# First batch: two or three groups of weight transposes behind each half unit instead of five or six behind a whole one

## The chip, the cores and the metric

The kernel runs on one core of a Trainium2 chip. The metric is the device time of one execution in microseconds; the number given for a kernel is the median of several runs. TensorE does the matrix products, VectorE and ScalarE the elementwise work, GpSimd a few reductions and DMA issues, SyncE DMA issues only. Each engine runs its own list of instructions in order and waits on semaphores that the others raise.

## The reference

Eight images of 768 channels and 32 x 32 positions pass two residual layers. The first normalises x in 32 groups, makes q, k and v with a 1x1 convolution, and runs an attention of 12 heads in which the scores are products of variances (of v and of k over the 64 channels of a head); the output goes through a second 1x1 convolution and is added to x. The second normalises again, shifts each channel by a whole number of positions, smooths it with a 3x3 kernel, and adds the result. Cut to the core:

```
qkv = x_flat @ W_qkv.T                       # x_flat: normalised x, (B, N, C); q is not used
var_v, var_k = var(v, ddof=1), var(k, ddof=1)
attn = softmax(var_v @ var_k^T * hd ** -0.5)
x = x + (attn @ v) @ W_proj.T + b_proj
x = x + conv3x3_per_channel(shift(groupnorm(x)))
```

## The kernel before

The batches run one after the other, and each has a phase A (the first key/value units), a span over six head pairs (p = 0 to 5, eight position tiles m each) and an end (the projection). Layer 1 of a batch is woven into the span of the next.

**Units.** A key/value unit `u` (`kv_unit`) multiplies the normalised x of two position tiles with the k and v weights of one head pair. Each position tile is a half of 18 matmuls: six channel blocks, three products each, since x and the weights are held as a high and a low float16 part (`h_sp`, `wkv_hi`, `wkv_lo`). Units go to two PSUM banks in turn. VectorE takes the statistics of a finished unit (`kv_stats`, L890), ScalarE then evicts v (`v_evict`, L696). Unit u waits for both of unit u-2. Phase A holds units 0 to 5: 0 to 3 are head pair 0, 4 and 5 the first half of pair 1.

**Weights, first batch only.** The weights come from memory untransposed. In units of their own, here called groups (`w_unit`), TensorE transposes three 128x128 blocks of a row of weights into one PSUM bank (`transpose_weights`, L1562), ScalarE writes the high float16 part (`weight_first`, L804), and VectorE the low one (`weight_second`, L1253). There are 36 groups: 0 to 23 for k and v (`WKU` is 24), 24 to 35 for the projection. Groups 0 to 3 come ahead of phase A (`W_FIRST`); `W_SIDE` says how many of the other 32 go behind each unit, through the function `beside_a` that each engine's `phase_a` calls as `beside`. The groups use banks 2 to 5 in turn, so group w may be transposed only when the low part of group w-4 is done:

```
bank = ps[:, 2 + u % 4, 0:3 * P]...           # w_unit
pe.wait_ge(s_wlo, w - 3)                      # beside_a on TensorE
```

VectorE's `beside_a` also makes, behind units 0 and 1, two maxima over the untransposed projection weights (`weights_max`, L1219), and behind unit 2 the scale of that matrix (`weights_scale`, L1262 to L1265, and `proj_f`, L1339).

**What comes behind.** When unit 3 has its statistics, VectorE makes the variances of head pair 0 (`variances`, L897 to L906); TensorE transposes them between the halves of unit 4 (`a_transpose`, L1407), VectorE copies the result (`a_out`, L913), SyncE writes it to memory (`a_write`, L448) and broadcasts two rows to all partitions (`a_broadcast`, L457). GpSimd waits until 24 groups are transposed, issues the six second loads of x (L633, into the room of the k and v weights), and then reduces k's maximum (`k_reduce`, L577). ScalarE's exponentials (L712) need the broadcast and `k_scales`; the weighing (`weigh`, L1439) needs the exponentials. Units 6 and 7 come first in the span.

Of the kernel before, what the change touches and what calls it, by code (L numbers as in the profile page):

```python
# [38 lines left out]
def gn_attention_displace(nc, x, w_qkv, w_proj, b_proj, offset, out):  # L39
    B, C, H, W = x.shape  # L40
    N = H * W
    CT = C // P
# [16 lines left out]
    UQ = MT // 2  # L59
# [25 lines left out]
    with ctx:  # L85
        def sb(name, shape, dt=F32):
            return ctx.enter_context(nc.sbuf_tensor(name, shape, dt))
# [18 lines left out]
        bt = sb("bt", [P, (NA_RING + 3) * N])  # L106
# [38 lines left out]
        def small(parts, *shape):  # L145
            n = 1
            for k in shape:
                n *= k
            v = bt[0:parts, cut_at[0]:cut_at[0] + n]
            cut_at[0] += n  # L150
            if len(shape) == 2:
                v = v.rearrange("p (a b) -> p a b", b=shape[1])
            return v
# [9 lines left out]
        wmax = [small(P, 3), small(P, 2)]  # L163
# [189 lines left out]
        WKU = KV // P * CT // 3  # L353
        THIRD = KV // P * C // 3
        W_FIRST = 4
        W_SIDE = (6, 6, 5, 5, 5, 5)
        Y_POOL = (1, 4)

        def w_row(q, kind):
# [3 lines left out]
        def w_beside(u):  # L363
            lo = W_FIRST + sum(W_SIDE[:u])
            return range(lo, lo + W_SIDE[u])

# [65 lines left out]
        def group_spread_y(dve, b):  # L432
            k = "y"
            g = gs[k]
            nc.vector.tensor_scalar(gout[k][:, :, 1], gd[k][:, :], 0.0, g[:, 1:2], ALU.mult, ALU.add)
            dve.wait_ge(s_pow[k], b + 1)
            nc.vector.tensor_scalar(gout[k][:, :, 0], gd[k][:, :], 0.0, g[:, 4:5], ALU.mult, ALU.add).then_inc(s_gout[k], 1)
# [227 lines left out]
        def _(act):  # L665
# [25 lines left out]
            def v_evict(b, u):  # L691

                q, g = divmod(u, UQ)
                act.wait_ge(s_bn, b * NU + u + 1)
                src = ps[:, kv_bank[u % 2], :].rearrange("p (m c) -> p m c", m=2)
                nc.scalar.activation(v_sb[:, q, 2 * g:2 * g + 2, :], src[:, :, 0:P], ACT.Copy, scale=V_DOWN).then_inc(s_vev, 1)  # L696
# [56 lines left out]

            def phase_a(b, beside=None):
                for u in range(UA):
                    v_evict(b, u)
                    if beside is not None:
                        beside(u)

            def span(b, l1, with_next, beside=None):  # L760
                later = l1 is not None
# [95 lines left out]
        def _(dve):  # L857
# [25 lines left out]
            def kv_stats(b, u):  # L883

                q, g = divmod(u, UQ)
                dve.wait_ge(s_kv, b * NU + u + 1)
                for m in (0, 1):
                    for c in range(4):
                        lo = m * 2 * P + c * HD
                        ins = nc.vector.bn_stats(st[:, 2 * g + m, c, :], ps[:, kv_bank[u % 2], lo:lo + HD])  # L890
                ins.then_inc(s_bn, 1)

            def variances(b, q):

                n = b * 4 * NP + 4 * q
                dve.wait_ge(s_bn, b * NU + (q + 1) * UQ)
                nc.vector.tensor_tensor(dm[:, :, :], st[:, :, :, 1], st[:, :, :, 4], ALU.subtract).then_inc(s_ach, 1)  # L897
                nc.vector.tensor_tensor(s2[:, :, :], st[:, :, :, 2], st[:, :, :, 5], ALU.add).then_inc(s_ach, 1)
                dve.wait_ge(s_ach, n + 1)
                nc.vector.tensor_tensor(sq[:, :, :], dm[:, :, :], dm[:, :, :], ALU.mult).then_inc(s_ach, 1)  # L900
                dve.wait_ge(s_ach, n + 3)
                nc.vector.scalar_tensor_tensor(m2[:, :, :].rearrange("p g m -> p m g"), sq[:, :, :], HD / 4.0, s2[:, :, :],
                                               ALU.mult, ALU.add).then_inc(s_ach, 1)
                dve.wait_ge(s_ach, n + 4)
                nc.vector.tensor_scalar(av[:, :, :], m2[:, 0:2, :], var_f[:, 0:1], None, ALU.mult)
                nc.vector.tensor_reduce(kmx[:, :], m2[:, 2:4, :], AX_X, ALU.max).then_inc(s_kmx, 1)  # L906

            def a_out(b, q, later):

                dve.wait_ge(s_ktp, b * NP + q + 1)  # L910
                if later or q:
                    dve.wait_ge(s_arow, (b * NP + q) * 16)
                nc.vector.tensor_copy(at[:, :], ps_at).then_inc(s_at, 1)  # L913
# [163 lines left out]
            def phase_a(b, l1, with_next, beside=None):  # L1077
                staged = l1 is not None and with_next
                for u in range(UA):
                    kv_stats(b, u)  # L1080
                    if l1 is not None:
                        if u == 1:
                            group_var(dve, "y", l1)
                        if u == 2:
                            group_spread_y(dve, l1)
                    if staged and u <= 2:
                        staged_stats(b + 1, u)
                    if beside is not None:
                        beside(u)
                    if u == UQ - 1:  # L1090
                        variances(b, 0)
                        a_out(b, 0, l1 is not None)
                        if l1 is not None:
                            masks_y(l1)
                            gn(l1, 0, g_t)
                    if u == UQ:
                        k_scales(b, 0)
                    if staged and u >= UQ:
                        staged_stats(b + 1, u - 1)
# [110 lines left out]
            def first():  # L1210
                n = [0]
# [6 lines left out]
                def weights_max(q, dst, src):  # L1218
                    nc.vector.tensor_reduce(dst, src, AX_X, ALU.max, apply_absolute_value=True).then_inc(s_wmax, 1)  # L1219
# [111 lines left out]

                def beside_a(u):

                    if u <= 1:
                        dve.wait_ge(s_wp_in, 16)
                        weights_max(4, wmax[1][:, u:u + 1], bt[:, u * CT * C // 2:(u + 1) * CT * C // 2])
                    if u == 2:
                        weights_scale(1)
                        link(nc.vector.tensor_scalar(proj_f[:, :], inv[:, 0:1], inv[:, 1:2], 1.0 / (H_UP * V_DOWN), ALU.mult, ALU.mult))  # L1339
                    for w in w_beside(u):  # L1340
                        weight_second(w)
# [34 lines left out]
        def _(pe):  # L1376
            def kv_unit(b, u, later, halves=(0, 1)):

                q, g = divmod(u, UQ)
                if halves[0] == 1:  # L1380
                    pass
                elif u >= 2:
                    pe.wait_ge(s_bn, b * NU + u - 1)
                    pe.wait_ge(s_vev, b * NU + u - 1)
                elif later:
                    pe.wait_ge(s_x1, b * PU - 5 + u)
                else:
                    pe.wait_ge(s_wlo, W_FIRST)
                if not later and halves[0] == 0 and u == UQ:
                    pe.wait_ge(s_wlo, 2 * W_FIRST)  # L1390
                for half in halves:
                    m = 2 * g + half
                    for k in range(CT):
                        if u == 0 and half == 0:
                            pe.wait_ge(s_hlo, b * CT + k + 1)
                        for n, (hp, wpart) in enumerate(((0, 0), (0, 1), (1, 0))):
                            last = nc.tensor.matmul(ps[:, kv_bank[u % 2], half * 2 * P:(half + 1) * 2 * P],  # L1397
                                                    h_sp[:, k, hp, m * P:(m + 1) * P],
                                                    wkv[wpart][:, k, q * 2 * P:(q + 1) * 2 * P],
                                                    start=(k == 0 and n == 0), stop=(k == CT - 1 and n == 2))  # L1400
                if halves[-1] == 1:
                    last.then_inc(s_kv, 1)

            def a_transpose(b, q):

                pe.wait_ge(s_kmx, b * NP + q + 1)
                nc.tensor.transpose(ps_at, av[:, :, :].rearrange("p s m -> p (s m)"), ident[:, :]).then_inc(s_ktp, 1)  # L1407
# [51 lines left out]

            def phase_a(b, later, beside=None):  # L1460
                for u in range(UA):
                    if u == UQ:
                        kv_unit(b, u, later, (0,))
                        a_transpose(b, 0)
                        kv_unit(b, u, later, (1,))
                    else:
                        kv_unit(b, u, later)
                    if beside is not None:
                        beside(u)

            def span(b, later):
                for p in range(NP):
# [163 lines left out]
```

## Time and profile before

| | us |
|---|---|
| median of 3 runs | 2051.96 |
| lowest and highest | 2048.73, 2055.91 |
| the profiled execution's own time | 2052.81 |
| its span, first to last instruction | 2051.1 |
| busy: TensorE / VectorE / ScalarE / GpSimd | 1977.6 / 1721.8 / 1207.1 / 271.0 |

The profile is one execution taken by the hardware's profiler. All times of rows are counted from the start of the span. A busy share is a mean over stages with different limits; which engine ends a stage is read from the chain of waits, which goes back from the last instruction to what released each one. Phase A of the first batch lies between 38.60 and 92.24 us.

### The profile page before, as it was taken

Reading aid. Unit: us, or ns where it says so; the run is one execution under the profiler, and the core shown is the slowest. Engines: PE = TensorE matmul, PEld = TensorE weight load, DVE = VectorE, ACT = ScalarE, POOL = GpSimd, SP = SyncE. Lnnn points to the kernel's source line nnn. Section 1 sums busy time; section 2 is a strip of 40 time slices with the busy share of each in tenths; the row PEclk is TensorE's granted clock in tenths of the full one; section 3 lists DMA queues with packets and bytes.
Section 4 is the critical chain, followed back from the end, with each engine's and each line's share of the span. In section 5 each row is a group of like instructions: output and inputs, shape, how many; then the busy total and the mean of one; then the engine's idle time right before and its main releaser. Section 6 shows DMA issues by size and latency. Waiting matters only on the chain.

```text
span 2051.1 us, 33578 instructions
## 1 busy us (share of the span) xinstructions
PE 1977.6 (96%) x12736; PEld 1113.4 (54%) x12736; DVE 1721.8 (84%) x3647; ACT 1207.1 (59%) x1322; POOL 271.0 (13%) x324
## 2 busy tenths in 40 slices
PE   5899999999999999999999999999999999999997
PEld 4656437553566536664375634756356553755443
DVE  7598777998689977899869997899868997589967
ACT  3466734677357762777627773477636777177820
POOL 2000001121011110111001210111101211011121
PEclk9999999999999999999999999999999999999998
DMA  8211312446234452445524472254523454144515
GB/s 327 83 53 48 118 65 74 135 145 176 83 113 156 127 166 70 130 132 171 159 63 125 136 196 92 82 146 136 166 83 125 145 163 117 44 129 119 155 42 184
DMA packets 110193, 255.19 MB, mean 124 GB/s; under 512 B 47312, under 2 KB 48080, under 8 KB 110032
## 3 DMA queue, kind: packets, MB, share of 16 engines
q0 software_dynamic: 31968, 116.41, 19.8%
q1 hardware_dynamic: 72016, 114.62, 18.1%
q10 hardware_dynamic: 6048, 22.02, 3.2%
q8 instruction: 100, 1.64, 0.3%
q14 instruction: 61, 0.50, 0.1%
HBM read 172.93 MB, written 79.73 MB: 123 GB/s over the span
## 4 chain that ended last, share of the span: by engine, by line
PE 69%; DVE 15%; DMA 6%; issue 5%; ACT 4%; SPq 1%; ACTq 0%; POOL 0%; DVEq 0%; POOLq 0%
PE ps L1397 28%; PE ps L1439 20%; PE ps L1454 17%; DVE bt L938 5%; DVE st L890 3%; ACT ring L712 3%; DMA a_sb<-a_rows 3%; PE ps L1414 2%; DMA a_rows<-at 2%; DMA xv<-in_L_conv_W_qkv 1%; DVE bt L1061 1%; DVE bt L1058 1%; DMA dt_sb<-d_sb 1%; DVE xv L1071 1%; DVE xv L1074 1%
## 5 line engine op out<-in xcount | busy, mean ns | idle before, releaser
L712 ACT ACTIVATE ring<-a_sb,coef 128x1024 f32<-128x1024 f32 x768 | 817.9, 1137 | 30.6 <-DMA a_sb<-a_rows 13.5
L1397 PE MATMUL ps<-wkv_hi,h_sp 128*128 128x256 f16 x4608 | 773.2, 274 | 11.0 <-DVE wkv_lo L1253 10.7
L1439 PE MATMUL ps<-ring,xv 128*64 128x512 f32 x3072 | 690.0, 598 | 15.8 <-ACT ring L712 14.4
L1397 PE MATMUL ps<-wkv_lo,h_sp 128*128 128x256 f16 x2304 | 630.0, 273 | 0.0
L938 DVE TENSOR_TENSOR bt<-bt,ring 128x1024 f32<-128x1024 f32 x512 | 597.0, 1213 | 2.9 <-ACT ring L712 1.7
L1397 PEld LDWEIGHTS ps<-wkv_hi,h_sp 128*128 128x128 f16 x4608 | 452.3, 98 | 91.7 <-issue 26.8
L1439 PEld LDWEIGHTS ps<-ring,xv 128*64 128x64 f32 x3072 | 210.0, 137 | 433.8 <-issue 392.8
L696 ACT ACTIVATE xv<-ps 128x256 f32<-128x256 f32 x192 | 72.5, 382 | 574.5 <-DVE st L890 573.6
L1454 PE MATMUL ps<-xv,wp_hi 128*128 128x512 f16 x1152 | 349.0, 379 | 3.2 <-DVE xv L1180 1.8
L890 DVE BATCH_NORM_STATS2 st<-ps 128x6 f32<-128x64 f32 x1536 | 217.2, 211 | 97.9 <-PE ps L1397 97.1
L1397 PEld LDWEIGHTS ps<-wkv_lo,h_sp 128*128 128x128 f16 x2304 | 226.1, 98 | 27.3
L1454 PE MATMUL ps<-xv,wp_lo 128*128 128x512 f16 x576 | 218.4, 379 | 0.0
L1454 PEld LDWEIGHTS ps<-xv,wp_hi 128*128 128x128 f16 x1152 | 112.7, 98 | 163.4 <-issue 26.2
L1180 DVE SCALAR_TENSOR_TENSOR xv<-ps,proj_f,xv 128x512 f32<-128x512 f32 x96 | 70.8, 740 | 86.8 <-PE ps L1454 82.2
L938 DVE TENSOR_TENSOR bt<-ring 128x1024 f32<-128x1024 f32 x96 | 113.3, 1219 | 33.0 <-ACT ring L712 29.6
L561 POOL DMA_INDIRECT bt<-shift_rows,first_i x42 | 72.4, 1724 | 177.3 <-DMA shift_rows<-bt 177.3
L577 POOL PARTITION_ALL_REDUCE kall<-kmx x48 | 44.0, 917 | 352.3 <-DVE kmx L906 352.3
L1454 PEld LDWEIGHTS ps<-xv,wp_lo 128*128 128x128 f16 x576 | 56.3, 98 | 63.0
L596 POOL DMA_DIRECT2D out<-xv x42 | 40.1, 956 | 355.3 <-DVE xv L1074 345.1
L738 ACT ACTIVATE xv<-bt 128x1024 f16<-128x1024 f32 x48 | 50.3, 1048 | 43.5 <-DVE bt L962 22.2
L752 ACT ACTIVATE xv<-bt,taps 128x1024 f32<-128x1024 f32 x42 | 48.0, 1142 | 30.1 <-DVE bt L1061 30.1
L859 DVE BATCH_NORM_STATS2 bst_y<-xv 128x6 f32<-128x512 f32 x96 | 64.9, 683 | 0.0
(174 smaller groups left out, 1362.9 us busy)
## 6 DMA issues: line engine op xcount, KB each, us to landing
a_sb<-a_rows SPq DMA_DIRECT2D x96, 512.0 KB, 4.9
out<-xv POOLq DMA_DIRECT2D x84, 512.0 KB, 5.3
xv<-in_x POOLq DMA_DIRECT2D x48, 512.0 KB, 3.6
h_sp<-in_x ACTq DMA_DIRECT2D x42, 512.0 KB, 5.5
shift_rows<-bt POOLq DMA_DIRECT2D x42, 512.0 KB, 3.3
bt<-r_rows SPq DMA_DIRECT2D x80, 256.0 KB, 4.1
bt<-in_x SPq DMA_DIRECT2D x24, 512.0 KB, 9.8
shift_rows<-ring SPq DMA_DIRECT2D x12, 528.0 KB, 15.4
```

The costliest lines, as they stand in the source:

```text
L561: nc.gpsimd.indirect_dma_start(dst, None, shift_rows[t].rearrange("c r -> (c r)").unsqueeze(0), bass.IndirectOffsetOnAxis(first_i[:, t:t + ...
L696: nc.scalar.activation(v_sb[:, q, 2 * g:2 * g + 2, :], src[:, :, 0:P], ACT.Copy, scale=V_DOWN).then_inc(s_vev, 1)
L712: nc.scalar.activation(ring_of(p, s, m), a_sb[:, h % 4, :], ACT.Exp, scale=coef[:, h, m:m + 1]).then_inc(s_exp, 1)
L738: nc.scalar.activation(o_sp[:, p, 0, :], r_t, ACT.Copy).then_inc(s_ohi, 1)
L752: nc.scalar.activation(x1[:, t, :], t_t, ACT.Copy, scale=taps[:, t, 0, 1:2]).then_inc(s_tapx, 1)
L859: nc.vector.bn_stats(bst[k][:, t, j, :], src[:, t, j * HALF:(j + 1) * HALF]).then_inc(s_bst[k], 1)
L890: ins = nc.vector.bn_stats(st[:, 2 * g + m, c, :], ps[:, kv_bank[u % 2], lo:lo + HD])
L938: nc.vector.tensor_tensor(acc_of(p, s), one, ring_of(p, s, m), ALU.add).then_inc(s_acc, 1)
L1180: nc.vector.scalar_tensor_tensor(cut, ps[:, pj_bank[u % 6], :], proj_f[:, 0:1], cut, ALU.mult, ALU.add).then_inc(s_x1, 1)
L1397: last = nc.tensor.matmul(ps[:, kv_bank[u % 2], half * 2 * P:(half + 1) * 2 * P], h_sp[:, k, hp, m * P:(m + 1) * P], wkv[wpart][:, k, q * ...
L1439: last = nc.tensor.matmul(ps[s * HD:(s + 1) * HD, o_bank[p % 2] + j, :], v_sb[:, p, m, s * HD:(s + 1) * HD], ring_of(p, s, m)[:, j * HALF: ...
L1454: last = nc.tensor.matmul(ps[:, pj_bank[u % 6], :], wp[wpart][:, k, t * P:(t + 1) * P], o_sp[:, k, op, j * HALF:(j + 1) * HALF], start=(k ...
```

## The change

The table `W_SIDE` has one entry for each half unit now: three groups behind each of the first eight halves, two behind each of the last four. On TensorE a half unit is followed by its groups, in the first batch only. VectorE takes the low parts behind a first half ahead of the unit's statistics, and those behind a second half after them (after the variances in unit 3). ScalarE writes all high parts of a unit ahead of its eviction. The maxima stay behind the statistics of units 0 and 1, the scale behind those of unit 2. GpSimd's program is as it was: the second loads of x still wait for 24 groups. The pieces below are the table, `phase_a` of ScalarE, `phase_a` of VectorE, `beside_a` of VectorE and `phase_a` of TensorE; a maximum's half of the weights is now numbered by `u // 2`.

```
-        W_SIDE = (6, 6, 5, 5, 5, 5)
+        W_SIDE = (3, 3, 3, 3, 3, 3, 3, 3, 2, 2, 2, 2)
...
             def phase_a(b, beside=None):
                 for u in range(UA):
+                    if beside is not None:
+                        beside(2 * u)
+                        beside(2 * u + 1)
                     v_evict(b, u)
-                    if beside is not None:
-                        beside(u)
...
             def phase_a(b, l1, with_next, beside=None):
                 for u in range(UA):
+                    if beside is not None:
+                        beside(2 * u)
                     kv_stats(b, u)
...
-                    if beside is not None:
-                        beside(u)
+                    if beside is not None and u != UQ - 1:
+                        beside(2 * u + 1)
                     if u == UQ - 1:
                         variances(b, 0)
+                        if beside is not None:
+                            beside(2 * u + 1)
                         a_out(b, 0, l1 is not None)
...
                 def beside_a(u):
-                    if u <= 1:
+                    if u in (1, 3):
                         dve.wait_ge(s_wp_in, 16)
...
+                        n = u // 2
...
-                    if u == 2:
+                    if u == 5:
                         weights_scale(1)
...
             def phase_a(b, later, beside=None):
                 for u in range(UA):
-                    if u == UQ:
+                    if u == UQ or beside is not None:
                         kv_unit(b, u, later, (0,))
-                        a_transpose(b, 0)
+                        if beside is not None:
+                            beside(2 * u)
+                        if u == UQ:
+                            a_transpose(b, 0)
                         kv_unit(b, u, later, (1,))
+                        if beside is not None:
+                            beside(2 * u + 1)
                     else:
                         kv_unit(b, u, later)
-                    if beside is not None:
-                        beside(u)
```

VectorE before, behind the last step of the preparation and up to unit 2 (`st<-ps` are a unit's statistics, `bt<-bt` a maximum, `wkv_lo<-ps` low parts):

```order
L1294 TENSOR_SCALAR var_f<-var_f 128x1
L890 BN_STATS st<-ps 128x6 x8
L1219 TENSOR_REDUCE bt<-bt 128x1
L1253 SCALAR_TENSOR_TENSOR wkv_lo<-ps,scale,wkv_hi 128x3x128 x6
L890 BN_STATS st<-ps 128x6 x8
```

The same place now:

```order
L1299 TENSOR_SCALAR var_f<-var_f 128x1
L1258 SCALAR_TENSOR_TENSOR wkv_lo<-ps,scale,wkv_hi 128x3x128 x3
L891 BN_STATS st<-ps 128x6 x8
L1224 TENSOR_REDUCE bt<-bt 128x1
L1258 SCALAR_TENSOR_TENSOR wkv_lo<-ps,scale,wkv_hi 128x3x128 x6
```

Three low parts have moved ahead of unit 0's statistics, and the row of six behind a maximum is now three of one half and three of the next.

TensorE before, from the end of unit 0 to the start of unit 1 (`ps<-ident` are transposes, three a group):

```order
L1397 MATMUL ps<-wkv_lo,h_sp 128x256
L1397 MATMUL ps<-wkv_hi,h_sp 128x256
L1562 MATMUL ps<-ident,xv 128x128 x18
L1397 MATMUL ps<-wkv_hi,h_sp 128x256
L1397 MATMUL ps<-wkv_lo,h_sp 128x256
```

TensorE now, from the end of unit 0's first half to the start of its second:

```order
L1403 MATMUL ps<-wkv_lo,h_sp 128x256
L1403 MATMUL ps<-wkv_hi,h_sp 128x256
L1571 MATMUL ps<-ident,xv 128x128 x9
L1403 MATMUL ps<-wkv_hi,h_sp 128x256
L1403 MATMUL ps<-wkv_lo,h_sp 128x256
```

The row of six groups behind a unit has become a row of three behind each half.

VectorE before, behind the statistics of unit 3 (`dm` to `kmx` are the variances, `at<-ps` the copy for the attention rows):

```order
L890 BN_STATS st<-ps 128x6 x8
L1253 SCALAR_TENSOR_TENSOR wkv_lo<-ps,scale,wkv_hi 128x3x128 x3
L1253 SCALAR_TENSOR_TENSOR wp_lo<-ps,scale,wp_hi 128x3x128 x2
L897 TENSOR_TENSOR dm<-st 128x32
...
L906 TENSOR_REDUCE kmx<-m 128x2
L913 COPY at<-ps 16x128
```

The same place now:

```order
L891 BN_STATS st<-ps 128x6 x8
L898 TENSOR_TENSOR dm<-st 128x32
...
L907 TENSOR_REDUCE kmx<-m 128x2
L1258 SCALAR_TENSOR_TENSOR wp_lo<-ps,scale,wp_hi 128x3x128 x3
L914 COPY at<-ps 16x128
```

The variances stand right behind the statistics now, and three low parts between them and the copy.

## Rows read from the trace of the kernel before

**Rows 1.** The page, part 4: the chain that ended last, shares by engine.

```profile
PE 69%; DVE 15%; DMA 6%; issue 5%; ACT 4%; SPq 1%; ACTq 0%; POOL 0%; DVEq 0%; POOLq 0%
```

**Rows 2.** The chain of waits in order of time: start us, us, what.

```profile
38.60 6.05 PE ps L1397 x36
...
44.74 1.15 DVE st L890 x8
45.89 2.45 DVE bt L1219
...
49.02 0.52 PE ps L1562 x3
...
69.67 3.94 PE ps L1397 x36
...
79.42 0.28 PE ps L1407
...
92.24 7.86 PE ps L1397 x72
100.10 7.02 PE ps L1439 x32
```

**Rows 3.** Busy us in phase A: TensorE, loads, VectorE, ScalarE, GpSimd; granted clock; DMA share.

```profile
38.60:92.24 53.64, 41.00 (x315) 34.61 (x316) 30.01 (x95) 17.29 (x37) 4.20 (x8) 0.94 0.33 115
```

**Rows 4.** TensorE's waits, 44 to 93 us: us in total, times, longest.

```profile
PE ps L1562 <- DVE wkv_lo L1253: 9.2, 4, 3.1
PE ps L1562 <- DVE wp_lo L1253: 2.9, 2, 1.5
```

**Rows 5.** The same by microsecond; the clock stands third last, GB/s last.

```profile
49.00:50.00 1.00, 0.98 (x6) 0.78 (x7) 1.00 (x3) 0.43 (x1) 0.00 (x0) 0.71 0.00 0
50.00:51.00 1.00, 1.00 (x6) 0.75 (x6) 0.97 (x2) 0.70 (x2) 0.00 (x0) 0.50 0.00 0
...
52.00:53.00 1.00, 1.00 (x7) 0.74 (x6) 0.00 (x0) 0.00 (x0) 0.00 (x0) 0.58 0.00 0
...
76.00:77.00 1.00, 0.62 (x6) 0.59 (x7) 1.00 (x3) 1.00 (x4) 1.00 (x3) 1.00 0.43 94
...
90.00:91.00 1.00, 0.22 (x3) 0.00 (x0) 0.09 (x1) 0.87 (x3) 0.00 (x0) 1.00 0.09 37
```

**Rows 6.** Timeline, TensorE and VectorE: start, us, what [idle before <-releaser].

```profile
44.47 1.47 PE L1562 MATMUL ps<-ident,xv 128*128 128x128 f32 x12
49.02 1.40 PE L1562 MATMUL ps<-ident,xv 128*128 128x128 f32 x6 [3.07 <-DVE wkv_lo L1253]
...
76.38 0.55 PE L1562 MATMUL ps<-ident,bt 128*128 128x128 f32 x3 [1.47 <-DVE wkv_lo L1253]
...
48.26 3.42 DVE L1253 SCALAR_TENSOR_TENSOR wkv_lo<-ps,scale,wkv_hi 128x384 f16<-128x384 f32 x6
...
67.32 0.13 DVE L1262 TENSOR_REDUCE inv<-bt 128x1 f32<-128x2 f32 x1
...
67.87 0.21 DVE L1339 TENSOR_SCALAR proj_f<-inv 128x1 f32<-128x1 f32 x1
...
78.34 0.21 DVE L897 TENSOR_TENSOR dm<-st 128x32 f32<-128x32 f32 x1
...
79.20 0.16 DVE L906 TENSOR_REDUCE kmx<-m 128x2 f32<-128x16 f32 x1
```

**Rows 7.** Timeline: the six loads, the attention rows' write and broadcast, the exponentials.

```profile
74.90 3.48 POOL L633 DMA_DIRECT2D xv<-in_x  x6 [15.17 <-PE ps L1562]
...
80.04 0.34 SPq L448 DMA_DIRECT2D a_rows<-at  x1
...
85.26 1.67 SPq L457 DMA_DIRECT2D a_sb<-a_rows  x2
...
92.75 8.41 ACT L712 ACTIVATE ring<-a_sb,coef 128x1024 f32<-128x1024 f32 x8
```

**Rows 8.** DMA issues, 79 to 81 us: KB each, us to landing.

```profile
a_rows<-at SPq DMA_DIRECT2D x1, 8.0 KB, 5.2
```

More of the change, by code:

```diff
@@ L1332, in beside_a @@
                 def beside_a(u):
-                    if u <= 1:
+                    if u in (1, 3):
                         dve.wait_ge(s_wp_in, 16)
-                        weights_max(4, wmax[1][:, u:u + 1], bt[:, u * CT * C // 2:(u + 1) * CT * C // 2])
-                    if u == 2:
+                        n = u // 2
+                        weights_max(4, wmax[1][:, n:n + 1], bt[:, n * CT * C // 2:(n + 1) * CT * C // 2])
+                    if u == 5:
                         weights_scale(1)
```

## The prediction

> **What bounds the kernel now.** The page first: 69% of the chain that ended last runs over TensorE and 15% over VectorE [rows 1]. The change touches only the first batch's opening, so I took the chain there next [rows 2]. From 38.60 to 92.24 us TensorE forms the first six key/value units (36 matmuls each, L1397) and transposes 32 groups of weights (three 128x128 transposes each, L1562, one PSUM bank per group). The reader is to see that the chain leaves TensorE after each unit: statistics on VectorE (L890), in the first two units a maximum over the projection weights (L1219), then a low weight part (L1253), and only then three transposes and the next unit. The reason is the ring of four banks: group w may be transposed only when VectorE has taken the low part of group w-4, so a row of six groups stalls after four. The 53.64 us hold 41.00 us of busy TensorE, hence 12.64 us idle [rows 3]; the waits name the low parts for 9.2 + 2.9 = 12.1 us of it [rows 4]. The longest gap, 3.07 us, is also followed by a granted clock of 0.50 (1.2 GHz) until 52.8 [rows 5, 6]. After 92.24 the chain is TensorE back to back [rows 2], so what is taken out before 92.24 moves the whole rest forward, provided the first exponentials are ready as early.
>
> **What the work costs without waits.** Unit 0 takes 6.05 us (its first matmuls run at half pace, and it keeps that), a unit at full clock 3.94 us, a half of one 1.97 [rows 2]. Twelve transposes take 1.47 us, one alone 0.27, so the pace is (1.47 - 0.27)/11 = 0.109 us each, 0.327 a group [rows 6]; 32 groups are 10.47. The small transpose between the halves of unit 4 is 0.28 [rows 2]. Sum: 6.05 + 5 x 3.94 + 10.47 + 0.28 = 36.50 us. The opening takes 53.64, so 17.14 us of waiting and slow clock can go at most.
>
> **The change, part by part.**
>
> 1. *Groups spread over half units.* Nothing is added or removed on any engine: 32 groups, 32 high parts on ScalarE, 32 low parts and two maxima on VectorE. Two or three groups now follow each half, and a half's 1.97 us lies between one row of groups and the next. VectorE needs per unit 6 low parts at 3.42 us and statistics 1.15 [rows 2, 6], 4.6 us; TensorE needs 3.94 + 6 x 0.327 = 5.9. So VectorE keeps pace where it does nothing else, and the stalls before units 1 to 6 go, but for the next two points.
>
> 2. *The maxima.* They stand after the statistics of units 0 and 1, ahead of low parts 7 to 9 and 13 to 15. The chain from the end of unit 0 (44.65) over statistics, maximum and one low part to the next transpose (49.02) is 4.37 us [rows 2], and it now runs beside TensorE. In it TensorE has three groups, a half and one group more: 0.98 + 1.97 + 0.33 = 3.28 us. Group 11 (and 17, a unit later) therefore waits 4.37 - 3.28 = 1.09, and the next group another 0.56 - 0.33 = 0.23 (a low part's pace is 0.56: six in 3.42 with the last at 0.61 [rows 6]). Two stalls of 1.32 are 2.64 us. Bounds: 0, if the low part comes just in time, and 2 x 3.07, the wait that stands there now [rows 6]. I take 2.64, since every piece of it has a row.
>
> 3. *Scale and variances.* After unit 2 VectorE makes the projection's scale (67.32 to 68.08, 0.8 us), after unit 3 six small operations (78.34 to 79.36, 1.0) [rows 6]. The groups behind the next half need a low part at 0.1 + 1.15 + 0.8 + 0.61 + 0.14 = 2.8 us after unit 2's end, and 3.0 after unit 3's; TensorE is there at 3.28. They are hidden with 0.3 to 0.5 us to spare; without that cover each would cost up to its 1.0 us. Taken at 0, with 0 to 2.0 kept for the range.
>
> 4. *The eviction of v behind the high parts on ScalarE.* What is queued behind the six high parts of a unit is now its eviction; unit u+2 waits for that, more than a whole unit (5.9 us) later. 0.
>
> 5. *The clock.* In the trace of before the idle spell of 3.07 us was followed by a clock of 0.50; the one of 1.47 us that ended at 76.38 was not, the clock there is 1.00 [rows 5, 6]. The longest idle now is 1.09 us, so I keep 1.00 from unit 0's middle on. The Trainium skill, "TensorE: Matmul & The Clock Gate", section "A second HAM failure mode: psum-queue depth-cycling", speaks against this change: frequent micro-idling between matmul groups that cycle through PSUM banks lets the clock swing between its two levels. By that rule the two new stalls could each bring a slow stretch back, and the time would be the second rival's below; by the rows it is not.
>
> 6. *x's second loads and what follows.* GpSimd issues six loads of 512 KB when 24 groups are transposed, before at 74.90 [rows 7]. Now group 23 ends about 14.0 us before unit 6 (five halves, 12 groups, the small transpose), at 63.8. The same queue then holds the reduction of k's maximum, free of the loads 3.5 us later, at 67.4; the variances that it waits for come at about 68.5. SyncE's write of the attention rows (8 KB) is issued at about 70.5 (before 80.04) and took 5.2 us while the loads ran; the broadcast went out at 85.26, 10.36 us after the first load. With the loads at the same rate that is 63.9 + 10.4 = 74.3, and the traffic that ended 5.7 us later, by 91 [rows 5, 7, 8], ends by 80.0. TensorE reaches the first weighing 7.86 us [rows 2] behind unit 6's start, at 85.7. Eight exponentials take 8.41 us [rows 7] and the eighth is needed 5.27 us into the weighing (three quarters of 7.02), so they must begin by 82.6. They can begin at 80.0. Cost 0, with 2.6 us to spare; if the cover is gone, every us later is a us lost.
>
> **Sum.** 36.50 + 2.64 = 39.14 us, so unit 6 starts at 77.74 in place of 92.24: **14.5 us** less. The rest of the program is the same code with the same waits and moves forward with it. The profiled execution's own time is 2052.81 (span 2051.1), which gives 2038.3; it stands 0.85 us above the median of the runs, 2051.96, so the forecast is **2037.5 us**, 0.7% less.
>
> **The rivals.**
>
> *A larger gain.* Group 11 finds its low part, since the stall is a difference of 4.37 and 3.28 us and small shifts decide: up to 2.6 us more, 2034.9. For it: the modelled ends of the transposes. Against it: VectorE does nothing but this chain there.
>
> *The clock falls in the new stalls.* The slow stretch in before is some 3.4 us long (0.6 us of the slice from 49 to 50, two whole ones, 0.8 of that from 52 to 53) and costs half of that, 1.7 [rows 5]. Two of them: 2040.9. The gap of 1.47 us that left the clock at 1.00 speaks against it. The Trainium skill's page named in point 5 is what speaks for it.
>
> *VectorE falls behind, or the broadcast comes late.* If points 2 and 3 come at their upper ends, 6.1 - 2.6 + 2.0 = 5.5 us less is gained: 2043.0. A broadcast that lands 4 us after 82.6 gives 2041.5. For it: the loads now run beside denser work, and the write of the rows waited for them before.
>
> *The gain is given back.* The change does what it says on TensorE, but the first weighing starts no earlier, since the attention rows come when they did: TensorE then waits at the first weighing and the time is 2052. Against it: statistics of unit 3, the small transpose and the loads all come 10 us earlier, and nothing else is in the queues [rows 8].
>
> *Slower.* The short stalls come so often that the clock stays at 0.50 through the whole opening. Place: units 0 to 5. Price: the work at full clock after unit 0's first half is about 36.5 - 4.1 = 32.4 us, and doubles; the stalls vanish in it. The opening would be 36.5 + 32.4 = 68.9 us, 15.3 above the 53.64 of today: 2067. It decides from the point where about 29 us of the opening run at 0.50 (half of that is the 14.5 gained). Against it: with the longer gaps of today the clock is 0.94 over the opening [rows 3].
>
> **How the numbers follow.** Forecast 0.64; larger gain 0.10; clock 0.09; VectorE or broadcast 0.09; given back 0.06; slower 0.02. The runs of before spread from 2048.73 to 2055.91, 3.2 below and 3.9 above their median. Low end: the larger gain less that spread, 2034.9 - 3.2 = 2031.7, taken as 2032. High end: the clock rival and the spread, 2040.9 + 3.9 = 2044.8, which also takes in 2043.0: 2045. What is left out is the given-back and the slower case and the outer part of the spread. A measurement of this kernel can tell about 0.3%, 6.2 us, from no change: the bound is 2045.8. Faster: 0.64 + 0.10 + 0.09 + 0.07 of the third rival's 0.09 = 0.90; same: 0.02 + 0.06 = 0.08; slower 0.02.
>
> **What would show it.** In the chain of the changed kernel unit 6 starts near 77.7; the only TensorE waits on low parts between 44 and 78 are two of about 1.1 us (and two of 0.2) behind the first halves of units 1 and 2; the granted clock is 1.00 from there on; busy TensorE over the opening falls to some 36.5 us of 39. The six loads start near 63.9, the first exponential near 80, and the first weighing near 85.7 without a wait. A wait of the weighing on ScalarE, a clock of 0.50 after 44 us, or a VectorE row that runs without idle through the opening would make the prediction wrong.

## The result and the profile after

The changed kernel takes 2037.0 us (median of five runs, 2036.07 to 2040.55), the kernel before 2051.96 on the same chip; the ratio is 0.9931 with a 95% interval of 0.9907 to 0.9955. That is 15 us less, and clear of the 0.3% that can be told here. The profiled execution took 2037.14 us, its span 2035.4, against 2052.81 and 2051.1.

The chain of waits over phase A (start us, us, what; TensorE's units are L1403 now, its transposes L1571, VectorE's statistics L891 and maxima L1224), which answers to [rows 2]:

```profile
38.93 4.02 PE ps L1403 x18
42.95 1.27 PE ps L1571 x9
44.22 1.98 PE ps L1403 x18
46.20 0.02 issue
46.23 1.15 DVE st L891 x8
47.38 2.45 DVE bt L1224
49.83 0.54 DVE wkv_lo L1258
50.36 0.14 issue
50.50 0.52 PE ps L1571 x3
51.02 0.01 issue
51.02 0.52 PE ps L1571 x3
51.54 1.98 PE ps L1403 x18
...
58.86 1.96 PE ps L1403 x18
60.82 0.98 PE ps L1571 x9
61.81 1.97 PE ps L1403 x18
...
78.29 7.86 PE ps L1403 x72
86.15 7.02 PE ps L1445 x32
```

The chain leaves TensorE only twice more, behind units 0 and 1, each time over a maximum; from 58.86 us on it is halves of 1.97 us and groups without a break. The busy time of the stretch and TensorE's waits in it answer to [rows 3] and [rows 4]:

```profile
38.93:78.29 39.36, 37.28 (x315) 33.09 (x316) 29.67 (x92) 17.34 (x36) 4.22 (x8) 1.00 0.40 142
```

```profile
PE ps L1571 <- DVE wkv_lo L1258: 2.1, 2, 1.0
```

Phase A has shrunk from 53.64 to 39.36 us, its idle TensorE from 12.64 to 2.1, and the granted clock is 1.00 where it was 0.94. (In both traces the clock's row reads 1.00 from the start, although unit 0's first half runs at half pace, 4.02 us for 1.97; for the same pace the trace of e11 below reads 0.50. The row is thus to be read from unit 0's middle on.) What follows the units, in the timeline, answers to [rows 7]:

```profile
64.75 3.50 POOL L633 DMA_DIRECT2D xv<-in_x  x6 [7.09 <-PE ps L1571]
...
70.78 0.34 SPq L448 DMA_DIRECT2D a_rows<-at  x1
75.23 0.81 SPq L457 DMA_DIRECT2D a_sb<-a_rows  x2
...
79.21 8.54 ACT L712 ACTIVATE ring<-a_sb,coef 128x1024 f32<-128x1024 f32 x8
```

The loads, the write and the broadcast have all moved forward, and the exponentials begin 6.9 us ahead of the weighing at 86.15; TensorE waits for none of them.

Whether the rest only moved can be read from SyncE's writes of attention rows, 48 of them, six a batch. The second and the last, first of the kernel before, then of the changed one:

```profile
113.42 0.32 SPq L448 DMA_DIRECT2D a_rows<-at  x1
...
1927.21 0.51 SPq L448 DMA_DIRECT2D a_rows<-at  x1
```

```profile
99.48 0.32 SPq L448 DMA_DIRECT2D a_rows<-at  x1
...
1912.20 0.32 SPq L448 DMA_DIRECT2D a_rows<-at  x1
```

The lead is 13.94 us at the second and 15.01 at the last; in between it wanders from 13.3 to 15.1. So the opening made 14 us of it, and the last 1.7 us of the span's 15.7 come from later batches, in which the change touches nothing; the table below shows how far these scatter.

### The profile page after: what moved, and what is told of

Read it like the earlier page. It is cut to its first block, busy times and chain, and to the rows that moved or that the text cites. A ratio compares the mean times of both kernels' runs of the same rounds, so it can differ in the third digit from the quotient of the medians.

```text
span 2035.4 us, 33578 instructions
## 1 busy us (share of the span) xinstructions
PE 1972.4 (97%) x12736; PEld 1111.3 (55%) x12736; DVE 1721.7 (85%) x3647; ACT 1208.1 (59%) x1322; POOL 272.3 (13%) x324
## 4 chain that ended last, share of the span: by engine, by line
PE 84%; DMA 6%; DVE 5%; ACT 2%; issue 2%; SPq 0%; ACTq 0%; POOL 0%; DVEq 0%; POOLq 0%
PE ps L1403 35%; PE ps L1445 26%; PE ps L1460 17%; PE ps L1420 3%; DMA a_sb<-a_rows 2%; DMA a_rows<-at 2%; ACT ring L712 2%; DVE bt L939 1%; DVE st L891 1%; DMA xv<-in_L_conv_W_qkv 1%; DMA dt_sb<-d_sb 0%; PE ps L1413 0%; PE ps L1571 0%; PE ps L1506 0%; DVE bst_x L860 0%
## 5 line engine op out<-in xcount | busy, mean ns | idle before, releaser
L1403 PE MATMUL ps<-wkv_hi,h_sp 128*128 128x256 f16 x4608 | 771.8, 273 | 11.0 <-DVE wkv_lo L1258 10.7
L1403 PE MATMUL ps<-wkv_lo,h_sp 128*128 128x256 f16 x2304 | 628.9, 273 | 0.0
L1403 PEld LDWEIGHTS ps<-wkv_hi,h_sp 128*128 128x128 f16 x4608 | 451.6, 98 | 90.8 <-issue 26.8
L891 DVE BATCH_NORM_STATS2 st<-ps 128x6 f32<-128x64 f32 x1536 | 217.9, 214 | 80.5 <-PE ps L1403 79.5
L1403 PEld LDWEIGHTS ps<-wkv_lo,h_sp 128*128 128x128 f16 x2304 | 225.8, 98 | 26.6
```

## The experiments

Most are read in the trace, since the opening's length varies by less than a microsecond (39.36 and 38.47 in two traces of the change) and the time by 2 us and more. The columns are unit 0's start, unit 6's start, the stretch between and its granted clock, then the stretch from the second to the last write of attention rows, which no edit is meant to change, and the time with the number of runs.

| kernel | unit 0 | unit 6 | length, us | clock | writes 2 to 48, us | time, us (runs) |
|---|---|---|---|---|---|---|
| before | 38.60 | 92.24 | 53.64 | 0.94 | 1813.8 | 2051.96 (5) |
| the change | 38.93 | 78.29 | 39.36 | 1.00 | 1812.7 | 2037.0 (5) |
| e1, groups behind whole units | 38.53 | 90.55 | 52.02 | 0.93 | 1815.3 | 2052.24 (1) |
| e2, low parts behind the statistics | 39.43 | 86.16 | 46.73 | 1.00 | 1818.4 | 2051.14 (1) |
| e3, maxima early | 39.20 | 75.56 | 36.36 | 1.00 | 1816.6 | 2039.34 (1) |
| e4, maxima twice | 39.27 | 87.26 | 47.99 | 0.93 | 1814.0 | 2047.43 (1) |
| e5, before with five banks | 38.75 | 88.95 | 50.20 | 0.90 | 1815.7 | 2051.59 (1) |
| e6, more loads | 39.19 | 79.19 | 40.00 | 1.00 | 1819.8 | 2045.79 (1) |
| e7, maxima early, TensorE warm | 38.74 | 74.03 | 35.29 | 1.00 | 1821.1 | 2037.78 (5) |
| e8, the change again | 38.78 | 77.25 | 38.47 | 1.00 | 1812.6 | 2038.77 (6) |
| e9, e3 timed | 39.30 | 75.52 | 36.22 | 1.00 | 1814.3 | 2036.64 (5) |
| e10, e7 again | 38.83 | 74.11 | 35.28 | 1.00 | 1819.0 | 2038.53 (6) |
| e11, transposes earlier | 38.73 | 75.15 | 36.42 | 0.94 | 1819.0 | 2038.50 (5) |
| e12, 16 transposes | 38.57 | 73.87 | 35.30 | 1.00 | 1814.1 | 2036.78 (5) |

The last column is not the measure of e1 to e6: e2's one run shows 1.6 us less than the kernel before beside it (2052.73), though its opening is 6.9 us shorter.

### e1: the groups back behind whole units

```
-        W_SIDE = (3, 3, 3, 3, 3, 3, 3, 3, 2, 2, 2, 2)
+        W_SIDE = (0, 6, 0, 6, 0, 5, 0, 5, 0, 5, 0, 5)
```

> The new code with the groups put back behind whole units (6, 6, 5, 5, 5, 5), so that only the order on ScalarE (high parts ahead of the eviction) and VectorE (variances of unit 3 ahead of its last low parts) is left of the change. Theory (the half units that lie between rows of groups bring the gain): unit 6 starts near 89.7 us, 2 to 3 us earlier than the 92.24 of before, since in units 3 to 5 the high parts no longer wait for the eviction behind the statistics; the gaps of about 3 us behind units 0 and 1 and the clock of 0.50 after them are back. Rival (the order on the two engines brings the gain): unit 6 near 78. Rival (the order brings nothing): near 92.

Unit 6 starts at 90.55. TensorE's gaps, start and length of what ended them:

```profile
49.89 1.04 PE L1571 MATMUL ps<-ident,xv 128*128 128x128 f32 x6 [3.06 <-DVE wkv_lo L1258]
...
60.84 1.25 PE L1571 MATMUL ps<-ident,xv 128*128 128x128 f32 x6 [3.00 <-DVE wkv_lo L1258]
...
70.15 0.52 PE L1571 MATMUL ps<-ident,xv 128*128 128x128 f32 x3 [1.36 <-DVE wkv_lo L1258]
...
77.43 0.55 PE L1571 MATMUL ps<-ident,bt 128*128 128x128 f32 x3 [1.52 <-DVE wkv_lo L1258]
...
83.77 0.55 PE L1571 MATMUL ps<-ident,bt 128*128 128x128 f32 x3 [0.45 <-DVE wp_lo L1258]
...
90.01 0.55 PE L1571 MATMUL ps<-ident,bt 128*128 128x128 f32 x3 [0.45 <-DVE wp_lo L1258]
```

The two long gaps stand as they did; those behind units 4 and 5 have gone from 1.47 to 0.45, since the high parts no longer wait for the eviction. The order on ScalarE and VectorE by itself is thus worth 1.6 us of the opening, a little less than expected (its gaps give 2.3; unit 0, which takes 7.00 us here in place of 6.05, takes some back), and the spread over half units the rest.

### e2: the new order on TensorE and ScalarE, low parts behind the statistics

```
-                    if beside is not None:
-                        beside(2 * u)
                     kv_stats(b, u)
...
+                    if beside is not None:
+                        beside(2 * u)
+                        if u != UQ - 1:
+                            beside(2 * u + 1)
```

> The change on TensorE and ScalarE, but VectorE takes all low parts of a unit behind its statistics, as before. Theory (a group waits for the low part four groups back, and VectorE must have taken it while TensorE works on a half): behind each of the second halves of units 0 to 3 TensorE waits about 1.8 us for the first low part behind the statistics (1.15 + 0.6 and two hand-overs), and about 0.9 us behind the first halves of units 1 and 2 for the maximum; unit 6 starts near 85, half of the gain is lost. Rival (TensorE's order alone is enough): unit 6 near 78.3.

Unit 6 starts at 86.16, the opening takes 46.73 us. TensorE waits six times:

```profile
49.01 1.04 PE L1571 MATMUL ps<-ident,xv 128*128 128x128 f32 x6 [1.59 <-DVE wkv_lo L1258]
...
53.04 1.04 PE L1571 MATMUL ps<-ident,xv 128*128 128x128 f32 x6 [0.69 <-DVE wkv_lo L1258]
...
74.50 1.07 PE L1571 MATMUL ps<-ident,bt 128*128 128x128 f32 x6 [1.43 <-DVE wkv_lo L1258]
```

Four waits of 1.4 to 1.6 us stand behind second halves and two of 0.7 behind first ones, 7.5 us in all. The new order on TensorE and ScalarE brings half of the gain; the other half needs VectorE to take the low parts of a first half before the unit's statistics.

### e3 and e9: the maxima early

```
-                    if u in (1, 3):
-                        dve.wait_ge(s_wp_in, 16)
-                        n = u // 2
-                        weights_max(4, wmax[1][:, n:n + 1], bt[:, n * CT * C // 2:(n + 1) * CT * C // 2])
...
+                dve.wait_ge(s_wp_in, 16)
+                for i in (0, 1):
+                    weights_max(4, wmax[1][:, i:i + 1], bt[:, i * CT * C // 2:(i + 1) * CT * C // 2])
                 phase_a(0, None, True, beside_a)
```

> The change, with the two maxima over the projection weights ahead of unit 0's low parts, where VectorE stood idle for 5.1 us. Theory (the two gaps of 1.03 us and their second waits of 0.2 us come from the maxima): no TensorE wait on a low part is left, unit 6 starts near 75.8 us in place of 78.29, the span is 2.4 us shorter. Rival (the gaps come from the statistics and the ring alone): unit 6 stays near 78.3.

Unit 6 starts at 75.56. The stretch's busy time:

```profile
39.20:75.56 36.36, 36.36 (x315) 33.04 (x316) 29.83 (x92) 17.01 (x36) 4.22 (x8) 1.00 0.43 148
```

TensorE is busy for the whole of it, with no wait on a low part. So the two gaps that the change leaves were the maxima, and what remains, 36.36 us, is the work, unit 0's slow first half included. VectorE makes both in the 5.1 us in which it had stood idle. Its one time was 2039.34 us, though, over the change's. Timed beside the change:

> The change itself once more, beside the next two kernels on one chip. It says how far a time can be told from another here: 2037 us with single runs some 2 us to either side, and eight batches of which the later seven differ from trace to trace by 1 to 3 us each way.

> The kernel with the maxima early again, timed: its opening was 2.7 us shorter than the change's in the trace, its one time 2.2 us longer. Theory (what the opening saves stays saved; the later batches scatter on their own): median 2.7 us under the change's, near 2034.5. Rival (something in the later batches gives it back): as the change or slower, 2037 or more.

The change took 2038.77 us there (ratio to before 0.9926, 0.9914 to 0.9938), the maxima early 2036.64 (0.9913, 0.9901 to 0.9926): 2.1 us less where 2.7 were expected. The opening's gain is shown; in the time the intervals overlap. It is the version that I would keep.

### e4: each maximum made twice

```
+                        for again in (0, 1):
+                            weights_max(4, wmax[1][:, n:n + 1], bt[:, n * CT * C // 2:(n + 1) * CT * C // 2])
+                            dve.wait_ge(s_wmax, 4 + 2 * n + again)
```

> The change, with each of the two maxima made twice, so that the two gaps of 1.03 us grow by 2.45 us to about 3.5. Theory: unit 6 starts 4.9 us later by the gaps, and each gap, now as long as the 3.07 us of before, is followed by a clock of 0.50 for about 3 us, 1.7 us each: near 86.5. Rival (the clock does not follow the length of the gap): near 83.2, clock 1.00.

Unit 6 starts at 87.26. The first gap, and the busy time by stretches around it (the clock stands third last):

```profile
53.93 1.12 PE L1573 MATMUL ps<-ident,xv 128*128 128x128 f32 x6 [3.75 <-DVE wkv_lo L1258]
```

```profile
53.00:55.00 2.00, 1.06 (x7) 0.84 (x8) 1.96 (x5) 0.52 (x1) 0.00 (x0) 0.94 0.00 0
55.00:57.00 2.00, 2.00 (x12) 1.40 (x10) 1.41 (x3) 0.64 (x2) 0.00 (x0) 0.50 0.00 0
```

Both gaps grew to 3.75 us, and the clock of 0.50 is back behind each. Of the 8.6 us that the opening grew, 5.4 are the gaps and the rest the clock. Only the length of the two gaps was changed, so it is their shortness that kept the clock at 1.00 in the change.

### e5: five banks and the order of before

```
-            bank = ps[:, 2 + u % 4, 0:3 * P].rearrange("p (q c) -> p q c", c=P)
+            bank = ps[:, 2 + u % 5, 0:3 * P].rearrange("p (q c) -> p q c", c=P)
...
-                    pe.wait_ge(s_wlo, w - 3)
+                    pe.wait_ge(s_wlo, max(w - 4, 1))
```

> The kernel before, its order untouched, with five PSUM banks for the groups in place of four (group w waits for the low part of group w-5). Theory (the ring is what binds the rows of groups): rows of five pass without a wait, so the gaps behind units 2 to 5 (1.5 to 1.6 us each) go, and only the sixth group behind units 0 and 1 waits, for about 2.9 us; unit 6 starts near 82.6 in place of 92.24. Rival (VectorE and ScalarE bind, not the ring): near 92.

Unit 6 starts at 88.95, not near 82.6: the opening is 3.4 us shorter than before, where 9.6 were expected. The waits behind the units went as expected: rows of five groups run through, and 5.4 us behind units 0 and 1 are left. But the wait at the small transpose has grown from 0.53 to 2.21 us, and the clock took much of the gain back:

```profile
49.92 0.52 PE L1562 MATMUL ps<-ident,xv 128*128 128x128 f32 x3 [2.74 <-DVE wkv_lo L1253]
...
77.84 0.28 PE L1407 MATMUL ps<-ident,av 128*16 128x128 f32 x1 [2.21 <-DVE kmx L906]
```

```profile
50.44 5.61 PE ps L1397 x36
...
60.86 5.60 PE ps L1397 x36
...
78.12 3.42 PE ps L1397 x18
```

```profile
79.00:80.00 1.00, 1.00 (x6) 0.74 (x5) 0.00 (x0) 0.00 (x0) 0.00 (x0) 0.50 0.98 389
```

Two units of 5.6 us and a half of 3.42 stand where 3.94 and 1.97 do at full clock, 4.8 us in all; the kernel before loses 2.1 in its two slow units (5.19 and 4.82). Unit 0 took 6.81 us for 6.05 as well. That the ring binds the rows of groups is shown, since only the number of banks was changed; my expectation left out the small transpose, and that gaps of 2.2 to 2.7 us can cost the clock as well.

### e6: the second loads twice

```
                 pool.wait_ge(s_wt, WKU)
+                for t in range(CT):
+                    pool.dma_start(x_copy[t], x_t[0, :, t, :]).then_inc(s_xcopy, 16)
                 for t in range(CT):
                     pool.dma_start(x1[:, t, :], x_t[0, :, t, :]).then_inc(s_x1in[t], 16)
```

> The change, with six more loads of x (512 KB each, into memory, read by nobody) ahead of the six second loads on GpSimd's queue. Theory (the write of the attention rows lands behind the loads, and the broadcast had 2 to 3 us to spare): the write lands about 10 us later, near 85, the broadcast ends near 90, the first exponential starts near 89 in place of 79.21, and TensorE waits 5 to 6 us at the first weighing; unit 6 itself stays near 78.3. Rival (the loads do not hold the rows up): first exponential and first weighing as with the change, 79.2 and 86.2.

The first two exponentials, and the chain over the write, the broadcast and the weighing:

```profile
85.57 1.15 ACT L716 ACTIVATE ring<-a_sb,coef 128x1024 f32<-128x1024 f32 x1 [5.35 <-DMA a_sb<-a_rows]
88.06 7.39 ACT L716 ACTIVATE ring<-a_sb,coef 128x1024 f32<-128x1024 f32 x7 [1.35 <-DMA a_sb<-a_rows]
```

```profile
71.67 6.66 DMA a_rows<-at
...
78.72 9.32 DMA a_sb<-a_rows
...
89.36 8.76 PE ps L1449 x32
```

The weighing starts 3.2 us later than the change's 86.15 and takes 8.76 us in place of 7.02, 5.0 us in all. That is near the 5 to 6 expected, but only 2.3 us of it is TensorE waiting for an exponential; unit 6 started 0.9 later for reasons of unit 0, and the 1.7 more in the weighing are the clock, which falls to 0.50 behind the wait. The last three loads land 17.8 us after their issue (the wait, the clock third last, the loads):

```profile
PE ps L1449 <- ACT ring L716: 2.3, 1, 2.3
90.00:92.00 2.00, 2.00 (x8) 0.58 (x6) 1.71 (x2) 2.00 (x3) 0.00 (x0) 0.50 0.04 8
xv<-in_x POOLq DMA_DIRECT2D x3, 512.0 KB, 17.8
```

The way there was another, too. The write landed after 6.66 us, at 78.33, with those loads still to land at about 89; it was the broadcast that took 9.32 us beside them in place of 4.7. The Trainium skill, "DMA: Bandwidth & Descriptors", section "Issuing engines are not separate DMA queues", says that transfers from different engines run on the same 16 DMA engines and interleave; the 6.66 us agree with that, and not with a write that stands behind the loads.

### e7, e10, e11 and e12: TensorE warm ahead of unit 0

```
+        WARM = 18
...
+                pe.wait_ge(s_hlo, 4)
+                for i in range(WARM):
+                    nc.tensor.transpose(ps[:, 1, 0:P], ident[:, :], ident[:, :])
                 phase_a(0, False, beside_a)
```

> The change with the maxima early, and 18 more transposes of the identity on TensorE ahead of unit 0, while it waits for the weights (their result is read by nobody). Theory (unit 0's first half takes 4.0 us, not 2.0, since TensorE stood idle before it): unit 0 runs its first half in about 2.0 us, unit 6 starts near 73.6, 4.7 us ahead of the change, and the time is near 2032.5. Rival (the first half is slow for another reason): unit 6 near 75.8 as with the maxima early alone, the time near 2034.6.

The opening takes 35.29 us, 1.1 less than e3's, and unit 6 starts at 74.03: unit 0's first half takes 2.2 us and no longer 4.0, but the early maxima, ending at 44.04, now hold TensorE up by 0.38 us. The time was 2037.78 us (0.9933, 0.9918 to 0.9947), no better than the change's, though the second attention write came 4.2 us earlier. From the second to the last write the trace took 1821.1 us, the change's 1812.7, before 1813.8. Three more kernels were run on that:

> The kernel with the maxima early and 18 transposes ahead of unit 0, timed beside the change on one chip. In the trace its first span is 4.2 us ahead of the change's, its median was 0.8 us behind. Theory (the later batches scatter on their own): median near 2033, 4 us under the change's. Rival (given back later): 2037 or more.

> The maxima early and the 18 additional transposes, but run as soon as TensorE comes to them (near 28 us), so that it stands idle again before unit 0: TensorE's list of instructions is as long as in the warm kernel, its opening is as with the maxima early alone (first half 4.0 us, unit 6 near 75.6). Theory (the later batches scatter on their own): time as with the maxima early, near 2036.6. Rival (the longer list of TensorE costs the later batches about 4 us): near 2040, with the wait of 1.5 us on VectorE's sums in the fourth batch that both traces of the warm kernel show.

> The warm kernel with 16 additional transposes in place of 18, so that its opening is the same to about 0.2 us and its list 4 instructions shorter. Theory (the later batches scatter on their own): near 2034, 2 to 3 us under the maxima early. Rival (something that hangs on the opening's new timing costs the later batches 4 us): as the warm kernel, near 2038.5, with the same wait in the fourth batch.

e10 took 2038.53 us (0.9922, 0.9909 to 0.9935), e11 2038.50 (0.9920, 0.9907 to 0.9934), e12 2036.78 (0.9917, 0.9901 to 0.9932). From the second to the last write: 1819.0, 1819.0 and 1814.1 us in their traces. In the fourth batch all of them show a wait of TensorE that neither the change nor e9 has; e10's, in us, times, longest:

```profile
PE ps L1420 <- DVE bt L940: 1.5, 1, 1.5
```

e7 and e11 have the same 1.5, e12 1.1. It comes with the additional instructions on TensorE's list, whether they warm it (e7, e10) or not (e11). It does not make the difference, though: the change has a wait of this size on the same line in its last batch (1.46 us at 1836.9), where e7, e10 and e11 have 0.3 and e12 none. And the stretch is as long without additional transposes, 1818.4 us in e2 and 1819.8 in e6.

Two things vary with the length of this stretch from trace to trace. TensorE's idle time in it is 23.0 us in the change, 23.1 in e2 and 28.9 in e7, and the clock of 0.50, which comes behind single waits, costs 1.7, 10.2 and 5.1 us. Without both, the 14 stretches are all 1785 to 1789 us long. So the 8.4 us by which e7's stretch is longer than the change's are idle time (5.9) and slow clock (3.4), to within a microsecond. Why the waits grow stays open, as does what delays VectorE in the fourth batch: e12, with nearly the same list as e7, has its opening and later batches only 1.4 us longer than the change's, and its five runs spread from 2032.18 to 2041.17. What is shown is that 1 us more in the opening can't be found again in the time of this kernel.

e11 settles one thing more. Its transposes end at 32 us, TensorE then stands idle for 6.63 us, and unit 0's first half takes 4.02 us again, at a granted clock of 0.50; where they end 0.3 to 0.7 us before unit 0 it takes 2.2 (e7), 2.7 (e10) and 2.0 (e12). So it is the idle spell right before unit 0 that makes its first half slow.

## Why the prediction was right, point by point

*The work.* Without waits 36.50 us were forecast, from unit 0, full units, groups and small transpose; e3, which has nothing else left, took 36.36. The sum of the opening, 39.14, came out at 39.36. Unit 0 gave 4.02 + 1.98 = 6.00 for 6.05; its first three groups took 1.27 us for 0.98, because the half pace lasted into them; nine transposes later on took 0.98 as counted; the small transpose cost 0.11 of the 0.28. That the sum is off by only 0.2 us is in part these two misses with opposite signs.

*The maxima.* The term of 2 x 1.32 us was made of the chain's 4.37 us and TensorE's 3.28. Measured are waits of 1.03 each for the 1.09, and the second group's delay behind them. e3 shows that they are the maxima's, and e4 what they cost when they grow.

*Scale, variances, eviction.* Taken at nothing, and no wait of TensorE stands there. The variances' cover held with three low parts behind them.

*The low parts ahead of the statistics.* The prediction counted VectorE's 4.6 us per unit against TensorE's 5.9 and said that it keeps pace. That holds only by the order: e2, with the same 4.6 us, waits 7.5 us. The point was right in its result and too short in its reason, since not the load of VectorE but the place of each low part in its list decides.

*The clock.* From unit 0's middle on it stayed at 1.00 as forecast; the rival in which short gaps pull it down fell. In the openings six gaps of 0.7 to 1.6 us left it at 1.00 (e2), while those of 2.2 us and more cost it (e5, e1, e4). The Trainium skill, "TensorE: Matmul & The Clock Gate", section "A second HAM failure mode: psum-queue depth-cycling", describes a kernel in which frequent micro-idling between groups of matmuls makes the clock swing between its two levels. The gaps of the change and of e2 do not bear that out.

*The broadcast.* Loads at 64.75 (forecast 63.9), write at 70.78 (70.5), broadcast out at 75.23 (74.3), exponentials at 79.21 (80.0), weighing at 86.15 (85.7). The spare time of some 2.6 us was not tested at its edge; e6 shows that the cost sets in when six more loads run. The reason that the forecast leaned on, a write and broadcast that end a fixed time after the loads, was wrong where e6 tests it, since there the write lands among the loads; the number held since in the change the loads end about when it lands.

*The rest moves along.* 14.5 us were forecast; the opening gave 13.94 (unit 0 began 0.33 later, the rest is the first groups' pace), the profiled times differ by 15.67 and the medians by 14.96. The difference between them is the later batches' scatter, which the range allowed for. That the median, 2037.0, came within 0.5 us of the forecast is luck: the opening gave 0.6 us less than forecast, and the two medians of this kernel, 2037.0 and 2038.77 (e8), are 1.8 apart.

## What to carry to other kernels

Where a ring of buffers joins three engines, count how much work the first of them does between two turns of the ring, and put its other work there in pieces: rows of six groups behind a unit stalled TensorE for 12 us in a stretch of 54, three behind each half for 2. Both lists have to be changed, the waiting engine's and the one that frees the buffers; the waiting engine's without the other brought half (e2), and the other alone was not run. Look then for what the freeing engine does ahead of its release (here two maxima of 2.45 us), and move that to where it stands idle.

## What the runs showed of the hardware

TensorE's granted clock after a gap in the opening, by the length of the gap: it stayed at 1.00 (2.4 GHz) after 1.03 us (the change), 1.43 to 1.59 us (e2) and 1.47 us [rows 5, 6], and went to 0.50 (1.2 GHz) after 2.21, 2.67 and 2.74 us (e5), 3.00 and 3.06 (e1) and 3.75 (e4). Between 2 and 3.3 us the length does not decide by itself. In the second batch of the change a wait of 2.7 us is followed by a clock of 0.50, in the third one of 3.0 is not (the waits by batch, then the two batches with their mean clock third last; from 474 to 476 us it is 0.50):

```profile
PE ps L1445 <- ACT ring L712: 2.7, 1, 2.7
PE ps L1445 <- ACT ring L712: 3.6, 2, 3.0
300.00:543.00 243.00, 239.91 (x1561) 134.12 (x1559) 209.77 (x445) 149.98 (x162) 33.81 (x38) 0.99 0.44 129
543.00:786.00 243.00, 238.88 (x1558) 132.99 (x1557) 209.75 (x445) 149.97 (x162) 32.36 (x38) 1.00 0.44 129
```

In e2 one of 1.98 us (at 972.12) is followed by it, in e9 one of 3.30 (at 2017.87) is not. In all 14 traces no gap of up to 1.85 us behind unit 0 took the clock down by itself, and each of 3.35 to 4.54 us did. What decides in between is not shown.

A write of 8 KB took 5.2 us [rows 8] and 6.66 us (e6) while loads of 512 KB ran, and 4.4 us in the change; in e6 it landed before the loads were through.

From the second to the last write of attention rows this kernel took from 1812.6 to 1821.1 us in 14 traces, and up to 1819.8 without additional transposes, although the code there is the same. A gain of less than about 3 us is read from the trace of its stretch here and not from the time.
